# One high and one low/high operand for the attention scores, one projection per batch, loop written out

## The diff under test

HI and QL hold a batch's two operands, each [128, 2, 256] and in two buffers: HI the rounded projection, QL its low part in the first 16 of every 32 rows and the projection itself in the other 16. A score is now eight matmuls, four of 32 rows (QL by HI) and four of 16 rows (HI by QL), and neighbours in the order lie on different rows of the array, as do the neighbouring shifts. There is one projection, one copy and one VectorE operation per batch. V goes from PSUM straight into VP, in two buffers, at the end of step 3; GpSimd writes only the mask column. The tile XV is gone, and the loop over batches is written out with constants. The core of the diff:

```diff
-        WQR = sb("WQR", [P, 4, 2, 4, DK])
-        SEL = sb("SEL", [8, 2, 2, P], F32R)
+        WQR = sb("WQR", [P, 2, 4, 2, DK])
+        SEL = sb("SEL", [40, 2, 2, P], F32R)
+        SPLIT = sb("SPLIT", [P, 1])
-        HI = sb("HI", [P, 2, T], F32R)
-        QA = sb("QA", [P, 4, T], F32R)
-        QB = sb("QB", [P, 4, T], F32R)
-        VS = sb("VS", [P, 2, NH, DV])
-        VP = sb("VP", [P, 2, NH, DV])
+        HI = [sb(f"HI{i}", [P, 2, T], F32R) for i in range(2)]
+        QL = [sb(f"QL{i}", [P, 2, T], F32R) for i in range(2)]
+        VP = [sb(f"VP{i}", [P, 2, NH, DV]) for i in range(2)]
-        NM2 = sb("NM2", [P, 2, 2, 2])
-        NMT = sb("NMT", [8, P], F32R)
+        NM2 = sb("NM2", [P, 2, 32])
+        NMT = sb("NMT", [40, P], F32R)
...
 # GpSimd
-            def values(b, used):
-                po.wait_ge(s_vs, b + 1)
-                if used:
-                    po.wait_ge(s_pv, 2 * b)
-                nc.gpsimd.tensor_copy(VP[:, :, :, DK], MASKT[:, :, bass.ds(b, 1)].broadcast_to([P, 2, NH]))
-                nc.gpsimd.tensor_copy(VP[:, :, :, 0:DK].rearrange("p k h d -> p (k h) d"),
-                                      VS[:, :, :, 0:DK].rearrange("p k h d -> p (k h) d")).then_inc(s_ve, 1)
+            def value_mask(b):
+                if b >= 2:
+                    po.wait_ge(s_pv, 2 * b - 2)
+                nc.gpsimd.tensor_copy(VP[b % 2][:, :, :, DK], MASKT[:, :, b:b + 1].broadcast_to([P, 2, NH])).then_inc(s_ve, 1)
...
 # TensorE
-            def project(b, half):
-                for i in range(2):
-                    ins = nc.tensor.matmul(ps[:, B_PJ, i * T:(i + 1) * T],
-                                           WQR[:, 2 * half + i].rearrange("p h r d -> p (h r d)"),
-                                           XM[:, bass.ds(b, 1), :].rearrange("p a t -> p (a t)"), start=True, stop=True)
+            def project(b):
+                if b:
+                    pe.wait_ge(s_vs, b)
+                    pe.wait_ge(s_xm, 1)
+                for g in range(2):
+                    ins = nc.tensor.matmul(ps[:, B_PJ, g * T:(g + 1) * T], WQR[:, g].rearrange("p h r d -> p (h r d)"),
+                                           XM[:, b, :], start=True, stop=True)
                 ins.then_inc(s_pj, 1)
...
-                for hh in range(2):
-                    for k in range(2):
-                        ins = nc.tensor.matmul(scores(j % 2)[:, hh, k * T:(k + 1) * T],
-                                               QA[64 * hh:64 * hh + 64, j, k * P:(k + 1) * P],
-                                               QB[64 * hh:64 * hh + 64, j, :], start=(k == 0), stop=False,
-                                               skip_group_check=True)
+                hi, ql, g = HI[b % 2], QL[b % 2], j // 2
+                for k in range(2):
+                    cols = slice(k * P, (k + 1) * P)
+                    for hh in range(2):
+                        r = 32 * (2 * (j % 2) + hh)
+                        nc.tensor.matmul(scores(j % 2)[:, hh, k * T:(k + 1) * T], ql[r:r + 2 * DK, g, cols], hi[r:r + 2 * DK, g, :],
+                                         start=(k == 0), stop=False, skip_group_check=True)
+                    for hh in range(2):
+                        r = 32 * (2 * (j % 2) + hh)
+                        ins = nc.tensor.matmul(scores(j % 2)[:, hh, k * T:(k + 1) * T], hi[r:r + DK, g, cols], ql[r:r + DK, g, :],
+                                               start=False, stop=False, skip_group_check=True)
                 ins.then_inc(s_sc, 1)
...
-                for hh in range(2):
-                    for q in range(2):
+                for q in range(2):
+                    for hh in range(2):
+                        rows = slice(32 * hh, 32 * hh + 8)
                         ins = nc.tensor.matmul(
-                            scores(j % 2)[:, hh, :].rearrange("p (k t) -> p k t", k=2)[:, :, q * P:(q + 1) * P], SEL[:, q, hh, :],
-                            NMT[:].unsqueeze(1).broadcast_to([8, 2, P]), start=False, stop=True, skip_group_check=True)
+                            scores(j % 2)[:, hh, :].rearrange("p (k t) -> p k t", k=2)[:, :, q * P:(q + 1) * P],
+                            SEL[rows, q, hh, :], NMT[rows, :].unsqueeze(1).broadcast_to([8, 2, P]),
+                            start=False, stop=True, skip_group_check=True)
...
 # TensorE, step j of batch b
                 if j == 1:
-                    if has_next:
-                        pe.wait_ge(s_vs, b + 2)
-                        project(b + 1, 0)
+                    if b + 1 < NB:
+                        project(b + 1)
...
-                if j == 3 and has_next:
-                    pe.wait_ge(s_ab, 2 * b + 3)
-                    project(b + 1, 1)
...
-                if j == 0 and has_next:
-                    pe.wait_ge(s_ab, 2 * b + 2)
-                    project_v(b + 1)
...
+                if j == 3 and b + 1 < NB:
                     project_v(b + 1)
...
-            with pe.Fori(3, NB - 1) as b:
+            for b in range(NB):
                 for j in range(4):
-                    step(b, j, True, True, True)
+                    step(b, j)
...
 # ScalarE: values(b) copies V from PSUM
-                nc.scalar.activation(VS[:, :, :, 0:DK].rearrange("p k h d -> p (k h) d"),
+                nc.scalar.activation(VP[b % 2][:, :, :, 0:DK].rearrange("p k h d -> p (k h) d"),
...
 # ScalarE, step j of batch b
-                if j == 1 and has_next:
-                    values(b + 1)
...
-                if j == 0 and has_next:
-                    turned_x(b + 1)
...
-                if j == 3 and has_next:
-                    high(b + 1, 1)
...
+                if j == 3 and b + 1 < NB:
+                    values(b + 1)
...
 # VectorE
-                for n in which:
-                    dst = (QA, QB)[n]
-                    ins = nc.vector.scalar_tensor_tensor(
-                        out=dst[:, 2 * half:2 * half + 2, :], in0=HI[:].bitcast(F32),
-                        scalar=C[:, C_SPLIT + n:C_SPLIT + n + 1], in1=q, op0=ALU.mult, op1=ALU.add)
+                nc.vector.scalar_tensor_tensor(
+                    out=QL[b % 2][:].rearrange("p g t -> p (g t)"), in0=HI[b % 2][:].rearrange("p g t -> p (g t)").bitcast(F32),
+                    scalar=SPLIT[:, 0:1], in1=ps[:, B_PJ, :], op0=ALU.mult, op1=ALU.add).then_inc(s_ab, 1)
...
-                nm = NEGMAX[:].rearrange("p h k -> p k h")
+                nm = NEGMAX[:].rearrange("p h k -> p k h").unsqueeze(1).broadcast_to([P, 2, 2, 2])
+                parts = NM2[:, :, 0:8].rearrange("p c (k r h) -> p c k r h", k=2, r=2)
```

More of the change, by code:

```diff
@@ L342, in low_features, with scatter @@
             def low_features(b):
-                wait_apart(po, s_xfh, b + 1, s_rowfill, 32)
-                nc.gpsimd.tensor_tensor(XFL[:, :, bass.ds(b * P, P)], YT[:], XFH[:, :, bass.ds(b * P, P)].bitcast(F32),
+                po.wait_ge(s_xfh, b + 1)
+                nc.gpsimd.tensor_tensor(XFL[:, :, b * P:(b + 1) * P], YT[:], XFH[:, :, b * P:(b + 1) * P].bitcast(F32),
                                         ALU.subtract).then_inc(s_xfl, 1)
-            def scatter(b, used):
-                if used:
+            def scatter(b):
+                if b:
                     po.wait_ge(s_scat, 16 * TOPK * b)
-                nc.gpsimd.tensor_copy(PAY[:, ROW - 1:ROW], CI[:, bass.ds(b, 1)].bitcast(F32)).then_inc(s_slot, 1)
-                wait_apart(po, s_place, b + 1, s_rowfill, 32)
+                nc.gpsimd.tensor_copy(PAY[:, ROW - 1:ROW], CI[:, b:b + 1].bitcast(F32)).then_inc(s_slot, 1)
+                po.wait_ge(s_place, b + 1)
                 nc.gpsimd.tensor_scalar(FITS[:], PLACE[:], float(CAP), None, ALU.is_lt).then_inc(s_slot, 1)
@@ L378, in _ @@
             low_features(0)
-            scatter(0, False)
-            with po.Fori(3, NB - 1) as b:
-                values(b, True)
+            scatter(0)
+            for b in range(3, NB):
+                value_mask(b)
                 low_features(b - 2)
[L383 to L390, removed]
+                scatter(b - 2)
+            for b in range(NB - 2, NB):
+                low_features(b)
+                scatter(b)
             po.wait_ge(s_scat, 16 * TOPK * NB)
@@ L454, in weigh @@
                         nc.tensor.matmul(ps[:, B_PO, n * T:(n + 1) * T], SV[:, n].rearrange("p i d -> p (i d)"),
-                                         INVD[:, bass.ds(b, 1), :].rearrange("p a n -> p (a n)"),
-                                         start=(n == 0), stop=False, skip_group_check=True)
+                                         INVD[:, b, :], start=(n == 0), stop=False, skip_group_check=True)
                 for k in range(2):
@@ L506, in count, with step @@
                 nc.tensor.matmul(ps[:, B_FIN, 0:E], ONES[:], BEFORE[:], start=False, stop=True).then_inc(s_ct2, 1)
-            def step(b, j, has_prev, has_prev2, has_next, first=False):
+            def step(b, j):
                 if j < 3:
```

(192 more changed lines are left out.)

87 lines of the change are left out of this document (40 added, 47 removed).

## The program it belongs to

```python
# x: (8, 128, 256); mask: (8, 256); Wq, Wo: (128, 128); 8 heads of 16
q = transpose(x) @ Wq.T
qh = q.reshape(B, T, 8, 16).transpose(0, 2, 1, 3)
scores = einsum('bhqd,bhkd->bhqk', qh, qh) / sqrt(16)
logits = (scores * cmask + (1 - cmask) * -1e30) * rmask
ctx = einsum('bhqk,bhkd->bhqd', softmax(logits), qh)
a = transpose(ctx.reshape(B, T, 128) @ Wo.T)          # (8, 128, 256): 1024 tokens of 256
top_w, top_i = top_k(softmax(a @ gate_w.T), 6)        # tokens into 32 buffers of 256 rows
y = sum over the 6 experts of top_w * ((silu(xb @ w1) * (xb @ w3)) @ w2)
out = x + y + (silu(a @ sw1) * (a @ sw3)) @ sw2
```

## Where the time went without the edit

| what | value |
| --- | --- |
| median of 3 runs | 426.29 us (425.29 to 428.27) |
| profiled execution: its span | 426.4 us |
| PE busy | 305.3 us, 72% |
| VectorE (DVE) busy | 247.2 us, 58% |
| ScalarE (ACT) busy | 205.7 us, 48% |
| GpSimd (POOL) busy | 239.9 us, 56% |
| mean granted TensorE clock | 0.897 |
| chain that ended last | SPq 34% of the span, DMA 7%, issue 6%, PE 2% |

### Profiler output for the unedited kernel

How to read it: one execution, slowest core, us unless ns; L and a number is a source line. 1 busy time by engine, 2 the same in 40 slices (tenths; PEclk the granted TensorE clock), 3 DMA queues, 4 the chain that set the end, 5 groups by cost and what they waited for, 6 DMA issues and landing times.

```text
span 426.4 us, 7269 instructions
## 1 busy us (share of the span) xinstructions
PE 305.3 (72%) x2048; PEld 247.7 (58%) x2048; DVE 247.2 (58%) x596; ACT 205.7 (48%) x453; POOL 239.9 (56%) x246
## 2 busy tenths in 40 slices
PE   2369996998998799894987777667678567776300
PEld 1155664565666458883976766556678466676200
DVE  2674557689868825453676645656646556557303
ACT  2133445556646535532564654655645645646400
POOL 1730006646664663662357676676676676676853
PEclk9999999799969959996899889998988998989755
DMA  7999960201210210214378888888878878883576
GB/s 219 325 320 309 372 163 21 83 18 67 83 56 28 84 60 25 86 62 133 86 192 198 186 175 191 190 161 199 190 161 198 187 164 200 180 173 55 66 148 204
DMA packets 72098, 64.14 MB, mean 150 GB/s; under 512 B 13184, under 2 KB 70288, under 8 KB 72080
## 3 DMA queue, kind: packets, MB, share of 16 engines
q1 hardware_dynamic: 59472, 47.37, 37.6%
q0 software_dynamic: 11520, 15.50, 21.3%
q10 hardware_dynamic: 1088, 1.05, 0.7%
HBM read 35.27 MB, written 28.63 MB: 150 GB/s over the span
## 4 chain that ended last, share of the span: by engine, by line
SPq 34%; DMA 7%; issue 6%; PE 2%; DVE 2%; POOL 1%; ACT 1%; POOLq 0%; ACTq 0%
SPq L102 17%; SPq L98 4%; SPq L97 4%; DMA y<-O,META 3%; SPq L96 3%; SPq L94 3%; SPq L95 3%; DMA W<-in_L_ffn_w 2%; PE ps L1151 2%; DMA YS<-y 1%; POOL y L1105 1%; DVE W2L L1261 0%; ACT O L1218 0%; DVE XTL L1251 0%; POOL WUL L1111 0%
## 5 line engine op out<-in xcount | busy, mean ns | idle before, releaser
L1105 POOL DMA_INDIRECT y<-O,META x64 | 100.5, 1570 | 40.0 <-ACT O L1218 27.4
L1151 PE MATMUL ps<-XTH,WUH 128*128 128x256 f32 x192 | 61.7, 321 | 30.2 <-POOL WUL L1111 28.4
L1191 ACT ACTIVATE WUH<-WU 128x736 fp32r<-128x736 f32 x32 | 26.2, 818 | 84.0 <-DMA W<-in_L_ffn_w 74.9
L1111 POOL TENSOR_TENSOR WUL<-WU,WUH 128x480 fp32r<-128x480 f32 x32 | 44.3, 1384 | 35.0 <-ACT WUH L1191 35.0
L1151 PEld LDWEIGHTS ps<-XTH,WUH 128*128 128x128 f32 x192 | 41.4, 216 | 37.0 <-DVE XTL L1251 29.8
L1151 PE MATMUL ps<-XTH,WUL 128*128 128x256 f32 x192 | 59.1, 308 | 0.0
L1151 PE MATMUL ps<-XTL,WUH 128*128 128x256 f32 x192 | 59.0, 307 | 0.0
L368 POOL DMA_INDIRECT expert_rows<-PAY,SLOT x48 | 47.9, 998 | 18.8 <-issue 11.9
L1256 DVE TENSOR_TENSOR WUL<-WU,WUH 128x256 fp32r<-128x256 f32 x32 | 13.6, 425 | 73.5 <-ACT WUH L1191 73.5
L839 DVE TENSOR_REDUCE NEGMAX<-ps 128x4 f32<-128x1024 f32 x32 | 39.0, 1218 | 6.3 <-PE ps L429 6.3
L651 ACT ACTIVATE EX<-ps 128x1024 f32<-128x1024 f32 x32 | 32.7, 1023 | 18.7 <-PE ps L440 18.7
(11 more groups left out here) (156 smaller groups left out, 789.4 us busy)
## 6 DMA issues: line engine op xcount, KB each, us to landing
expert_rows<-FILL SPq DMA_DIRECT2D x2, 4624.0 KB, 28.7
XB<-expert_rows SPq DMA_DIRECT2D x32, 289.0 KB, 9.3
W<-in_L_ffn_w SPq DMA_DIRECT2D x64, 128.0 KB
WU<-in_L_ffn_w SPq DMA_DIRECT2D x32, 176.0 KB
WU<-in_L_ffn_w SPq DMA_DIRECT2D x32, 128.0 KB
y<-ZERO SPq DMA_DIRECT2D x2, 1280.0 KB, 20.4
WU<-in_L_ffn_w SPq DMA_DIRECT2D x32, 48.0 KB
y<-O,META POOLq DMA_INDIRECT x64
```

Of the source, the lines that this page charges most:

```text
L1105: po.indirect_dma_start(out=y_dram[m % 2], out_offset=bass.IndirectOffsetOnAxis(ap=META[m][:, k, 1:2].bitcast(I32), axis=0), in_=O[m][:, k ...
L1111: nc.gpsimd.tensor_tensor(WUL[m % 2][:, :, 0:POOLW], WU[m][:, :, 0:POOLW], WUH[m % 2][:, :, 0:POOLW].bitcast(F32), ALU.subtract).then_inc( ...
L1151: ins = nc.tensor.matmul(dst, w[n][:, k, a:b], xt[n][:, k, :], start=(k == 0 and w is WUH and xt is XTH), stop=(k == 1 and w is WUL))
L1191: nc.scalar.activation(WUH[m % 2][:].rearrange("p k n -> p (k n)"), WU[m][:].rearrange("p k n -> p (k n)"), ACT.Copy).then_inc(s_wh, 1)
```

## On the chip

Run time went up by 3.3%.

The kernel after takes 442.25 us (median of 4 runs, 441.43 to 442.99) against 427.28 us for the kernel before on the same chip (425.29 to 432.71): a ratio of 1.033, 95% interval 1.027 to 1.040. It is slower.

What follows compares the result with a forecast made beforehand. The prediction took TensorE's gapless rows to bound the first batches and the 14.2 us scatter ring those from batch 3 on. Gains of 8 plus 3 us gave 415 us, 404 to 427 in 8 of 10 cases.

Steps and rivals of the forecast that it cites:

- What the attention gains or loses should pass to the end: The attention ends with the last scatter and the experts start behind it, so its gain or loss reaches the end.
- The early batches: First batches, up to some 65 us, where TensorE's rows follow without a gap: together 6.5 to 11 us gained.
- one of VectorE's two drawn-out casts: Early batches: the mask product on GpSimd no longer waits for V, so one 2.6 us cast may be spared: 2.4 us.
- None of that is shortened. The change helps only rounds that attention stretched beyond it: From batch 3 on, the 14.2 us scatter ring stays; seven rounds of 15.5 us gain at most 9 us, 3 taken.
- the ring of the scatter: From batch 3 on: copy into PAY, count, places, six indirect DMAs, landing, next copy; 14.2 us, not shortened.
- the rounds that the prediction called stretched: Seven rounds of 15.5 us between first and last FITS, held longer than the 14.2 us scatter ring by attention.
- the matmuls of the first batches take the longer of two durations: Up to some 65 us on TensorE: 2.08 us for half a projection, 0.80 for a score, 1.22 for a shift.
- VectorE's three spared operations and the earlier copy of V thus bring little by themselves: From batch 3 on the scatter ring bounds the rounds, so these savings were said to bring little; no size of their own.
- The way to the other side that was named: Row groups not overlapping and code fetched: scores 0.80 us dearer early, some 10 us later, giving 433 us; slower 0.10.

## Looking back

### Why the prediction was wrong

The main cause of the outcome is TensorE's clock. From 75 to 180 us, through the whole steady part of the attention, TensorE ran at its lower level of 1.2 GHz (granted clock 0.50 in nearly every window), where the kernel before had 0.69 to 1.00. At that level TensorE's own rows fill 17.8 of 20 us and waits most of the rest, so TensorE sets the round, which went from 14.2 to 16.5 us per batch up to 20.1 to 20.6. Five such rounds cost 24.5 us, against 6.9 us gained ahead of them: 442.25 us in place of 427.28.

That missing work can cost the clock was shown from both sides, with the granted clock taken from 78 to 160 us. The kernel before with only its second projection half cut from 256 columns to 8 went from 0.87 to 0.52 and to 450.3 us, 1.065 of its time. The changed kernel (0.52) with two idle fp32 matmuls per batch put into a wait came back to 0.79 and 427.0 us, 1.006 of the time before where the change alone took 1.033; put where the projection half had stood, they brought back 0.65 and 436.4 us, 1.014. How much of the changed kernel's loss is the missing work, and how much a new wait of TensorE that is told below, is not separated: taking that wait away, with no work added, brought the clock back in part too.

Point by point:

- "What the attention gains or loses should pass to the end": right. From the last batch's places to the end it is 242.7 to 244.7 us in all eight kernels profiled.
- The early batches, 6.5 to 11 us gained by a projection half less in each of two batches, by shifts in two row groups and by one of VectorE's two drawn-out casts: right in size, 6.9 by the time at which GpSimd first uses a batch's places, and in part by luck. The casts gave 2.8 us where 2.4 were forecast. Another 3.65 lay ahead of the first row maximum (13.69 us in place of 17.34), where the prediction counted 2.1 for the projection half alone: its copy and its two VectorE operations stood in that path too. The lead grew to 8.25 us by the end of batch 1, and some of it was lost again to new waits and as the changed kernel reached the upper clock at 72 us, the kernel before at 62. Two row groups do work side by side: the shift fell from 1.22 to 0.62 us. The eight score passes cost 0.3 us more than the four did (1.02 us to the next instruction's start against 0.74), where the prediction had them cost the same, and the shift paid for that.
- "None of that is shortened. The change helps only rounds that attention stretched beyond it", a gain of 3 us: this is the step that failed. It took the length of the attention's round as something that can only fall when work is taken out, and so saw the ring of the scatter (filling the payload, places, six DMAs, their landing: 14.2 us) as the floor on which rounds would rest; in place of 3 us gained, five rounds lost 24.5 and the last two gained 1.4. The attention's round depends on TensorE's clock, and that on what TensorE does: the rounds that the prediction called stretched were those in which the kernel before had lost its clock for some us and then got it back (16.4 to 17.0 us, against 14.2 to 14.8 in those at the upper clock). The changed kernel got it back only once before 180 us, for some 3 us from 123 on, and at 1.2 GHz its round is 20.1 to 20.6 us, 18.9 without its new wait, and the scatter waits: GpSimd stood up to 8.6 us for places.
- That the matmuls of the first batches take the longer of two durations was read rightly from the rows (0.80 us a score, 0.50 from 62 us on), but taken as a feature of the early part alone, not as a level that could come back.
- "VectorE's three spared operations and the earlier copy of V thus bring little by themselves": no run tried them alone, and two of the operations stood in the 3.65 us of the early part. One thing was overlooked: the single operation that makes QL, the operand with the low parts, now stands on VectorE behind the context of the batch before, so TensorE waits 1.55 us for it once a batch. Exchanging the two on VectorE, and nothing else, took the time from 442.3 to 428.0 us, from 1.033 to 0.993 of before. By the rounds in that run, 1.3 us of each round is the wait itself; the rest is that the clock comes back in some rounds, to 0.62 on average over 78 to 160 us where it was 0.52.
- The way to the other side that was named, passes that do not overlap and code that has to be fetched, gave 433 us for reasons that did not occur (its terms, 1.1 us more in each of two early batches and 10 us later, less the cast, come to 436). Passes overlap, four wide passes in place of eight gave 444.0 us, and of TensorE's 10.2 us of idle time between 78 and 160 us all but 0.1 is waiting for VectorE, so the rows leave no stall open to code loading; the same written-out code has rounds of 13.9 us where the clock is high.

With QL made ahead of the context and two idle matmuls at each of two places a batch the changed kernel took 414.3 us, 0.979 of before (0.964 to 0.993), with the clock at 0.88. So the changed kernel gains when the clock is paid for and that order put right. That this lies near the 415 us forecast does not bear the forecast out: neither edit was part of it. Whether useful work, or other waits removed, would hold the clock as well was not tried. What it is about the missing projection that the clock answers to stays open too: the experiments varied how much of one kind of fp32 matmul there was, and where.

The page "TensorE: Matmul & The Clock Gate" of the Trainium skill says in Part 1 that "the default state is throttled, and activity releases the throttle". The trace agrees that there are two levels, 0.50 and 1.00, and that waits come ahead of a fall. As to the release it agrees only in part: idle matmuls in a wait brought the clock up from 0.52 to 0.79, but in the kernel before with half a projection less TensorE's rows stood without a gap for 60 us (100 to 160 us) at 0.50.

### What to carry to other kernels

Where TensorE is no more than a link in a chain of engines, read its granted clock stage by stage before taking work from it, and price the stage at both levels; here the clock of the kernel before fell and recovered several times, and less work made it slower (450.3 us, 1.065 of the time before). When two operations are merged into one, look where in its engine's order the one now stands: here the merged one stood behind an operation that waited for TensorE, and TensorE waited 1.55 us for it in each batch. If the clock is lost, a few idle matmuls in waits that exist anyway are a cheap test of what it costs.

### What the runs showed of the hardware

- Rows of TensorE without a gap are no sign that the clock will rise. In the kernel before with half a projection less, TensorE's rows fill 20.00 of 20.00 us in three windows in a row and the granted clock stays at 0.50. Ends of matmuls are modelled in the profile, so this is what the rows show and not a measure of how full the array was.
- The record of the granted clock reads 1.00 from the start to 72 us in the kernel before, although a score takes 0.80 us up to 62 us, as it does later at a granted clock of 0.50 (0.80 at 72.93), and 0.50 us from 62.35 to 67.18. Until the first fall is recorded, durations tell the level here, and the record does not.
- A cast of 128x8 values on VectorE took 1.85 us beside GpSimd's long product, and 0.17 later.
